# Two image layers on one core: mirrored rows formed in the second stage, planes kept channel by channel, q through DRAM, v in plain float, stage one in another order

## The chip, the cores and the metric

The kernel runs on the 8 NeuronCores of one Trainium2 chip. Each core computes one of the 8 images of the batch; the cores exchange nothing. The time is the device time of the slowest core in microseconds (us).

## What is computed

Each core holds x as 128 channels by 128 x 128 pixels in float32. Two layers follow each other:

```
layer 0: e = depthwise 3x3 conv(x + position) + conv_b
         xf = layernorm over channels(e); q = relu(Wq xf), k = relu(Wk xf), v = Wv xf      (8 heads of 16)
         out = (q (k^T v)) / (q . sum k);   x1 = proj_w out + proj_b + x
layer 1: q, k, v = W_qkv x1;   attn = softmax(scale * q k^T) over the 16 channels of a head
         out_s = proj_s (attn v + depthwise 3x3 conv(v))
         out_f = proj_f irfft2( rfft2(x1) * rfft2( ff2 gelu(ff1 x1) ) )
         y = x1 + out_s * sigmoid(gate_fs out_f + b) + out_f * sigmoid(gate_sf out_s + b)
```

## The kernel before

Every engine has a hand-written stream; semaphores join them. The image is cut into 32 steps (`STEPS`) of four rows, 512 pixels each, two steps being a pair. `skewed([(lag, stage), ...])` writes one engine's order: in its turn i it calls each stage for step i - lag, in the order of the list. `done(engine, s, t, ago)` waits until s has counted t + 1 - ago. There are four stages.

- **Stage one** (0 to 219.5 us): DVE runs seven of nine taps of the convolution as a chain of L1083 (`add_tap(n, m)`, pair n, tap m), on top of a seed, the tap that ACT writes (`make_seed`, L846, two buffers of a pair). PE adds one tap, the position part and the centring (`center`, L611 to L614, into bank t % 2), ACT squares and takes the root (`square_up`, L854 and L858), DVE inverts and normalizes (L1129, L1135), PE turns (L623), ACT scales (L865), PE makes k (L632) and q (L639), ACT rectifies both (L871, L876; q into `plane_b`), and PE adds to the context (L645). The tap order in DVE's turn for the odd step of pair n - 1 is: tap 5 of pair n - 1, tap 0 of pair n, tap 6 of pair n - 1. Tap 0 of pair n waits for its seed and for `centered` of the second step of pair n - 2; tap 6 releases `conv0`, for which `center` of pair n - 1 waits.
- **Stage two** (219.5 to 375.5): q is read against the context (`read_out`, L664), divided (DVE L1158 to L1164), turned (L673), split in a high and a low part, projected (L575 to L577), x is added (`add_x`, L1174, from `plane_a`), the sum x1 is stored to DRAM, turned (L690, bank 4), copied twice by ACT (L898, L900), its Gram matrix added (L706), and taken through ff1, gelu and ff2 (`make_s`, L716, bank 6). Turned x1 goes by DMA into `plane_b`, s by DVE (L1180) into `plane_a`. Chunks come in the order `chunk_of`.
- **Stage three** (375.5 to about 589): 32 steps of four channels. DVE folds the upper and the lower half image of each plane into sums and differences (`fold`, L1005 and L1006, for x and for s), PE transforms columns (L728), ACT and DVE split the results (L924 to L927; L1270 to L1273), PE transforms rows (L739, banks 2 to 5), ACT copies two of them (L933, L934), DVE multiplies (L1280), POOL packs the products (L1362 to L1365), PE transforms back (L748, L749) and ACT copies the result into `plane_b` (L940).
- **Stage four** (to 840.5): v = W x1 from a rounded x1 and its low part, both from DRAM; the second convolution on DVE (L1070), inverse columns (L795) of rows that a DMA brings out of `plane_b`, projections, gates, and y. POOL forms the gated sum (L1374, L1377, L1383).

Of the names: `ring` holds 36 buffers of 512 numbers, `ring_r` is the same memory in the rounded type, `bank` is PSUM, 8 banks. L numbers are lines of the kernel before.

## Time and profile before

| | |
|---|---|
| median of 3 runs | 842.75 us (842.03 to 894.75) |
| the profiled execution | 842.03 us, its span 840.5 us |
| spans of the 8 cores | 837.5 to 840.5 us |
| busy over the span | PE 86%, DVE 87%, ACT 52%, POOL 42% |
| mean granted TensorE clock | 0.937 to 0.969 of full |
| DMA | 86.45 MB |

The spans of the cores lie within 3 us, so one core's trace speaks for all. What lies outside the span is 1.5 us. Busy shares are means over four stages that differ, so they have to be read by stage.

### The profile page before, as it was taken

How to read it: one execution, taken by the hardware profiler on the slowest of the kernel's cores; microseconds unless marked ns; L12 is line 12 of the kernel's file. 1: busy time of each engine (PE TensorE's matmuls, PEld its weight loads, DVE VectorE, ACT ScalarE, POOL GpSimd, SP SyncE). 2: the span in 40 equal slices, each digit the busy share in tenths (PEclk: the TensorE clock that was granted, in tenths of full speed). 3: DMA queues.
4: the chain of work that ended last, by engine and by line, in shares of the span. 5: the costliest groups of instructions: out<-in, count | busy, mean ns of one | idle time of the engine just before them, and what ended most of it. 6: DMA issues, size and time to landing. Idle time of an engine off the chain costs nothing.

```text
span 840.5 us, 15956 instructions; the slowest of 8 cores (837.5 to 840.5 us)
## 1 busy us (share of the span) xinstructions
PE 724.3 (86%) x4479; PEld 592.9 (71%) x4479; DVE 731.8 (87%) x1018; ACT 436.3 (52%) x1000; POOL 350.0 (42%) x288
## 2 busy tenths in 40 slices
PE   0489999999799999987989899999888788788775
PEld 0478988888589999976878788888545445454443
DVE  2989999994388888877999999996999999999995
ACT  1157666676265656643444444444755545456333
POOL 1001110110033223213555555565177877779776
PEclk9989999999899999997999999999999999999999
DMA  7881122220034445453000000002645546545233
GB/s 175 203 207 44 47 51 52 51 52 1 1 144 184 177 163 188 164 189 101 2 1 2 1 1 1 2 1 55 195 152 188 187 134 200 168 153 173 88 114 100
DMA packets 61700, 86.45 MB, mean 103 GB/s; under 512 B 6568, under 2 KB 24624, under 8 KB 61616
## 3 DMA queue, kind: packets, MB, share of 16 engines
q1 hardware_dynamic: 57008, 77.05, 28.5%
q0 software_dynamic: 4608, 8.39, 4.2%
q8 instruction: 40, 0.66, 0.3%
q14 instruction: 44, 0.36, 0.2%
HBM read 43.47 MB, written 25.17 MB: 82 GB/s over the span
## 4 chain that ended last, share of the span: by engine, by line
PE 47%; DVE 35%; issue 14%; DMA 2%; ACT 1%; DVEq 1%; SPq 0%; ACTq 0%
DVE ring L1070 12%; DVE ring L1006 6%; PE bank L612 4%; DVE ring L1280 4%; PE bank L664 4%; DVE ring L1005 4%; PE bank L645 3%; PE bank L632 3%; PE bank L614 3%; PE bank L639 3%; PE bank L716 3%; PE bank L575 3%; PE bank L577 3%; PE bank L576 3%; PE bank L706 2%
## 5 line engine op out<-in xcount | busy, mean ns | idle before, releaser
L1070 DVE SCALAR_TENSOR_TENSOR ring<-plane_a,taps,ring 128x1024 f32<-128x1024 f32 x112 | 201.6, 1810 | 6.1 <-ACT ring L965 2.1
L1083 DVE SCALAR_TENSOR_TENSOR ring<-plane_a,taps,ring 128x1024 f32<-128x1024 f32 x105 | 132.8, 1277 | 5.8 <-PE bank L614 3.9
L1350 POOL TENSOR_TENSOR ring_r<-ring,ring_r 128x512 fp32r<-128x512 f32 x31 | 39.9, 1288 | 141.3 <-ACT ring_r L891 141.3
L575 PE MATMUL bank<-ring_r,weights_high 128*128 128x512 f32 x160 | 87.2, 545 | 12.3 <-DVE ring L1308 9.0
L1341 POOL DMA_DIRECT2D ring_r<-in_patches x32 | 17.1, 536 | 168.0 <-PE bank L614 167.1
L728 PE MATMUL bank<-squares,ring 128*128 128x128 f32 x512 | 70.2, 284 | 13.7 <-DVE ring L1273 10.3
L728 PEld LDWEIGHTS bank<-squares,ring 128*128 128x128 f32 x512 | 63.4, 196 | 18.0 <-issue 17.9
L1383 POOL TENSOR_TENSOR ring<-ring 128x512 f32<-128x512 f32 x31 | 66.6, 2150 | 21.9 <-DVE ring L1308 21.9
L739 PE MATMUL bank<-ring,squares 128*128 128x260 f32 x256 | 67.2, 408 | 8.9 <-DVE ring L1280 8.7
L1362 POOL TENSOR_TENSOR ring<-ring 128x260 f32<-128x260 f32 x32 | 25.5, 798 | 110.0 <-DVE ring L1280 110.0
L1374 POOL TENSOR_TENSOR ring<-ring 128x512 f32<-128x512 f32 x31 | 53.6, 1730 | 37.9 <-ACT ring L982 34.4
L812 PE MATMUL bank<-plane_a,mix 128*128 128x512 f32 x64 | 38.1, 680 | 30.5 <-DVE ring L1070 30.5
L576 PE MATMUL bank<-ring_r,weights_low 128*128 128x512 f32 x160 | 63.8, 399 | 0.0
L577 PE MATMUL bank<-ring_r,weights_high 128*128 128x512 f32 x160 | 63.7, 398 | 0.0
L1377 POOL TENSOR_TENSOR ring<-ring 128x512 f32<-128x512 f32 x31 | 60.6, 1955 | 6.6 <-POOL ring L1374 6.6
L739 PEld LDWEIGHTS bank<-ring,squares 128*128 128x128 f32 x256 | 48.4, 199 | 20.1 <-issue 13.5
L989 ACT ACTIVATE ring<-bank 128x512 f32<-128x512 f32 x32 | 19.1, 598 | 75.5 <-PE bank L813 75.5
L575 PEld LDWEIGHTS bank<-ring_r,weights_high 128*128 128x128 f32 x160 | 31.2, 195 | 37.9 <-issue 36.3
L612 PE MATMUL bank<-ring,plane_a 128*128 128x128 f32 x256 | 57.0, 305 | 0.0
L1280 DVE TENSOR_TENSOR ring<-ring,bank 128x260 f32<-128x260 f32 x128 | 45.8, 420 | 7.6 <-ACT ring L934 5.2
L854 ACT ACTIVATE ring<-bank 128x128 f32<-128x128 f32 x128 | 33.6, 277 | 33.2 <-PE bank L614 33.2
L748 PE MATMUL bank<-squares,ring 128*128 128x128 f32 x256 | 50.1, 278 | 0.3
(161 smaller groups left out, 1953.8 us busy)
## 6 DMA issues: line engine op xcount, KB each, us to landing
ring<-x_scratch SPq DMA_DIRECT2D x64, 256.0 KB, 3.4
ring_r<-in_patches POOLq DMA_DIRECT2D x32, 256.0 KB, 3.0
x_scratch<-ring SPq DMA_DIRECT2D x32, 256.0 KB, 2.0
plane_b<-ring SPq DMA_DIRECT2D x32, 256.0 KB, 2.3
x_low_scratch<-ring_r SPq DMA_DIRECT2D x32, 256.0 KB, 2.4
ring_r<-x_low_scratch SPq DMA_DIRECT2D x32, 256.0 KB, 2.7
ring<-plane_b SPq DMA_DIRECT2D x32, 256.0 KB, 2.5
out<-ring SPq DMA_DIRECT2D x32, 256.0 KB, 3.2
```

The lines of the kernel that those rows point to most:

```text
L575: mm(out, left[0], right[1], start=True, stop=False)
L576: mm(out, left[1], right[0], start=False, stop=False)
L577: return mm(out, left[0], right[0], start=False, stop=True)
L612: mm(o, plane_a[:, t * ROWS + k + PE_TAP // 3, PE_TAP % 3:PE_TAP % 3 + W], ring[:, center_tap, 0:128], start=False, stop=False)
L728: last = mm(bank[:, i, k * 128:(k + 1) * 128], flat(slot)[:, k * 128:(k + 1) * 128], square("col_fwd"), start=True, stop=True)
L739: last = mm(bank[:, 2 + i, 0:4 * KW], square(m), ring[:, slot, 0:4 * KW], start=True, stop=True)
L1070: ins = v.scalar_tensor_tensor(out=eight(slots), in0=tap_rows(t // 2, own[m]), scalar=taps[:, own[m]:own[m] + 1], in1=eight(slots if m els ...
L1083: v.scalar_tensor_tensor(out=eight(parts(n)), in0=tap_rows(n, own[m]), scalar=taps0[:, own[m]:own[m] + 1], in1=eight(parts(n) if m else se ...
L1280: last = v.tensor_tensor(ring[:, prod(t, i), 0:4 * KW], ring[:, spec_x(xs), 0:4 * KW], bank[:, ss, 0:4 * KW], ALU.mult)
L1374: g.tensor_tensor(flat(base(t)), flat(out_s(t)), flat(gate_s(t)), ALU.mult).then_inc(pool_chain, 1)
L1377: g.tensor_tensor(flat(base(t)), flat(base(t)), flat(x1_again(t)), ALU.add).then_inc(base_done, 1)
L1383: g.tensor_tensor(flat(y_out(t)), flat(y_out(t)), flat(base(t)), ALU.add).then_inc(y_done, 1)
```

## The change

- Stage two takes its chunks as mirrored pairs from the middle outwards. Of an even step ACT keeps turned x1 and s in buffers (`copy_x1_t` second half, `keep_s`); with the odd step DVE writes their sum straight from the banks to the plane (`pair_x`, `pair_s`) and POOL the difference (`odd_x`, `odd_s`). The last pair is all DVE's. No turned x1 goes by DMA any more, no s is copied by DVE.
- The planes lie channel by channel (`plane_x` in `plane_b`, `plane_s` in `plane_a`), so that columns of stage three read them directly: `fold` is gone.
- q goes to DRAM as it is made and comes back in stage two, and x is loaded again from DRAM for `add_x`, as `plane_a` is overwritten.
- v1 is a plain float matmul (`WHOLE` instead of `SPLIT`); the low part of x1 is neither stored nor loaded, nor x1 rounded by ACT. The rows for the inverse columns are gathered by ACT (`gather_y`) instead of a DMA.
- Stage one: ACT's lags go from 9 and 7 to 7 and 5 while `make_seed` keeps 2; the first step's taps stand ahead of the patch weights; only two of the squares are loaded ahead of x; conv_b and parity come through POOL's queue; the weights are turned behind the second `center` and copied by ACT; the last two q are made behind the last context.

```diff
-            load_rows(slice(ROWS + 1, PIECE + 1), x_in[0])
-            load_vector("conv_b", patch_set)
-            sp.dma_start(parity[:, :], parity_d).then_inc(patch_set, 16)
-            sp.dma_start(squares[:, :, :], squares_d).then_inc(squares_in, 16)
+            sp.dma_start(squares[:, 0:2, :], squares_d[:, 0:2, :]).then_inc(squares_in, 16)
+            load_rows(slice(ROWS + 1, PIECE + 1), x_in[0])
...
+            def load_chunk(t):
+                done(sp, read_made, t, 4)
+                moved(sp, q_stored, chunk_of(t))
+                sp.dma_start(flat(q_in(t)), q_d[chunk_of(t)]).then_inc(q_loaded[t % 4], 16)
+                done(sp, x1_done, t, 4)
+                sp.dma_start(flat(x_in_b(t)), image_rows(x, chunk_of(t))).then_inc(x_reloaded[t % 4], 16)
...
-            skewed([(4, store_x1), (6, save_x1_t), (6, store_x1_low)])
+            skewed([(0, store_q)])
+            skewed([(4, store_x1), (0, after(4, load_chunk))])
...
-            skewed([(2, last_two_at_once(turn_normed)), (0, center), (0, prepare), (3, add_context), (2, make_k), (2, make_q)])
+            skewed([(2, last_two_at_once(turn_normed)), (0, center), (0, turn_weights), (0, prepare), (3, add_context), (2, last_two_at_once(make_k)),
+                    (2, before(STEPS - 2, make_q))])
...
-                mm_split(bank[:, v_bank(t), :], (high("v1"), low("v1")), (rounded(x1_in(t)), rounded(x1_low_in(t)))
-                         ).then_inc(v_made, 1)
+                mm(bank[:, v_bank(t), :], weight("v1"), flat(x1_in(t)), start=True, stop=True).then_inc(v_made, 1)
...
-            skewed([(9, last_two_at_once(scale_shift)), (7, square_up), (2, make_seed), (9, finish_k), (9, finish_q)])
+            skewed([(7, last_two_at_once(scale_shift)), (5, square_up), (6, keep_weights), (2, make_seed), (7, finish_k),
+                    (7, before(STEPS - 2, finish_q))])
...
-            skewed([(1, copy_out), (3, copy_x1_t), (4, make_gelu), (2, round_x1)])
+            skewed([(1, copy_out), (3, copy_x1_t), (5, before_last(keep_s)), (4, make_gelu), (2, round_x1)])
...
+            def pair_x(t):
+                if t % 2:
+                    done(dve, gram_high_done, t)
+                    done(dve, x1_t_kept, min(t, STEPS - 2))
+                    held, new = by_channel(flat(turned_x1(t - 1))), by_row(bank[:, 4, :])
+                    v.tensor_tensor(rows_for(plane_x, t, 0), held, new, ALU.add).then_inc(even_x_done, 1)
+                    if t == STEPS - 1:
+                        v.tensor_tensor(rows_for(plane_x, t, 1), held, new, ALU.subtract).then_inc(last_odd_done, 1)
...
-            skewed([(0, divide), (0, clear_edges), (1, cut_out), (2, add_x), (3, at_end(cut_last_x1)), (4, cut_gram),
-                    (5, save_s), (4, at_end(fold_first_x))])
+            skewed([(0, divide), (1, cut_out), (2, add_x), (3, at_end(cut_last_x1)), (3, pair_x), (3, cut_gram),
+                    (4, at_end(clear_edges)), (5, pair_s)])
...
-            skewed([(0, after(2, fold_up_x)), (0, fold_up_s), (1, split_up_s), (2, multiply), (0, softmax)])
+            skewed([(1, split_up_s), (2, multiply), (0, softmax), (1, at_end(clear_frame))])
...
-            skewed([(3, before_last(cut_x1))])
+            skewed([(3, before_last(cut_x1)), (4, odd_x), (6, odd_s)])
```

Three places show what moved. The first is ACT at the start of stage one; the 128x1024 rows are seeds (x_in2 is the seed of pair 2), the 128x128 rows with the `std` row behind them are `square_up` of one step. Before:

```order
L846 ACTIVATE ring<-plane_a,taps0 128x1024 [waits x_in1]
L846 ACTIVATE ring<-plane_a,taps0 128x1024 [waits x_in2,conv0]
L854 ACTIVATE ring,sumsq<-bank 128x128 [waits centered]
L854 ACTIVATE ring,sumsq<-bank 128x128 x3
L858 ACTIVATE std<-sumsq,eps 128x4 [waits ln_chain]
L854 ACTIVATE ring,sumsq<-bank 128x128 [waits centered]
L854 ACTIVATE ring,sumsq<-bank 128x128 x3
L858 ACTIVATE std<-sumsq,eps 128x4 [waits ln_chain]
L846 ACTIVATE ring<-plane_a,taps0 128x1024 [waits x_in3,conv0]
```

And now:

```order
L883 ACTIVATE ring<-plane_a,taps0 128x1024 [waits x_in1]
L891 ACTIVATE ring,sumsq<-bank 128x128 [waits centered]
L891 ACTIVATE ring,sumsq<-bank 128x128 x3
L895 ACTIVATE std<-sumsq,eps 128x4 [waits ln_chain]
L891 ACTIVATE ring,sumsq<-bank 128x128 [waits centered]
L891 ACTIVATE ring,sumsq<-bank 128x128 x3
L895 ACTIVATE std<-sumsq,eps 128x4 [waits ln_chain]
L921 ACTIVATE weights<-bank 128x1280 [waits pe_ready]
L922 ACTIVATE weights_high<-bank 128x384
L883 ACTIVATE ring<-plane_a,taps0 128x1024 [waits x_in2,conv0]
L902 ACTIVATE ring<-bank,vectors 128x512 [waits normed]
```

The seed of pair 2 stood ahead of the squares of step 0, and now stands behind those of step 1, the second step of pair 0; this distance holds for every later pair.

The second is DVE in stage two, one step. Before:

```order
L1158 TENSOR_SCALAR den<-bank 128x32 [waits read_made]
L1160 RECIPROCAL rden<-den 128x32 [waits small_chain]
L1164 TENSOR_TENSOR ring<-bank,rden 128x512 [waits small_chain,turned]
L1195 TENSOR_TENSOR ring_r<-bank,ring_r 128x512 [waits out_done,projected]
L1174 SCALAR_TENSOR_TENSOR ring<-bank,vectors,plane_a 128x512 [waits projected,x1_low_done,x1_turned,x1_stored0]
L1202 TENSOR_TENSOR ring_r<-ring,ring_r 128x512 [waits gram_high_done,gram_added]
L1180 COPY plane_a<-bank 128x4x128 [waits s_made]
```

And now, in a turn of an even number (in the others the two 128x128x4 rows are missing):

```order
L1206 TENSOR_SCALAR den<-bank 128x32 [waits read_made]
L1208 RECIPROCAL rden<-den 128x32 [waits small_chain]
L1212 TENSOR_TENSOR ring<-bank,rden 128x512 [waits small_chain,turned]
L1255 TENSOR_TENSOR ring_r<-bank,ring_r 128x512 [waits out_done,projected]
L1223 SCALAR_TENSOR_TENSOR ring<-bank,vectors,ring 128x512 [waits projected,x1_low_done,x1_turned,x1_stored0,x_reloaded0]
L1237 TENSOR_TENSOR plane_b<-ring,bank 128x128x4 [waits gram_high_done,x1_t_kept]
L1263 TENSOR_TENSOR ring_r<-bank,ring_r 128x512 [waits gram_high_done,x1_t_kept,gram_added]
L1247 TENSOR_TENSOR plane_a<-ring,bank 128x128x4 [waits s_made,s_kept]
```

The copy of s has gone, every second step has two paired sums, and the cut of the Gram part (the `ring_r` row on `gram_high_done`) reads the bank and stands a step earlier than before.

The third is DVE in stage three, one step. Before:

```order
L1005 TENSOR_TENSOR ring<-plane_b 128x64x4 [waits cols_made]
L1006 TENSOR_TENSOR ring<-plane_b 128x64x4
L1005 TENSOR_TENSOR ring<-plane_a 128x64x4 [waits cols_made]
L1006 TENSOR_TENSOR ring<-plane_a 128x64x4
L1270 COPY ring<-bank 64x260 [waits cols_made,rows_made]
L1271 COPY ring<-bank 64x4x63
L1272 COPY ring<-bank 64x4x63
L1273 COPY ring<-bank 64x260
L1280 TENSOR_TENSOR ring<-ring,bank 128x260 [waits spec_done]
L1280 TENSOR_TENSOR ring<-ring,bank 128x260 x3
```

And now:

```order
L1332 TENSOR_TENSOR ring<-ring,bank 128x260 [waits spec_done]
L1332 TENSOR_TENSOR ring<-ring,bank 128x260 x3
L1322 COPY ring<-bank 64x260 [waits cols_made,rows_made]
L1323 COPY ring<-bank 64x4x63
L1324 COPY ring<-bank 64x4x63
L1325 COPY ring<-bank 64x260
L1332 TENSOR_TENSOR ring<-ring,bank 128x260 [waits spec_done,packed]
```

The four halves of the folds have gone; what is left are the split copies and the products.

## Rows read from the trace of the kernel before

**Rows 1.** busy time by window: PE, PEld, DVE, ACT, POOL, PEclk, DMA share, GB/s

```profile
60.00:200.00 140.00, 139.82 (x1086) 123.92 (x1085) 126.67 (x141) 96.91 (x323) 12.69 (x24) 1.00 0.19 47
...
240.00:360.00 120.00, 120.00 (x892) 111.80 (x892) 99.55 (x184) 72.74 (x133) 34.79 (x27) 1.00 0.48 177
...
400.00:570.00 170.00, 154.67 (x1073) 140.63 (x1073) 167.74 (x326) 77.61 (x192) 93.39 (x105) 0.99 0.00 1
...
620.00:820.00 200.00, 162.99 (x590) 96.80 (x589) 197.29 (x144) 99.84 (x159) 155.32 (x80) 0.94 0.48 154
```

**Rows 2.** timeline, PE in stage one: start us, us, instruction, [idle before <-releaser]

```profile
100.83 0.30 PE L611 MATMUL bank<-ring_r 128*128 128x128 f32 x1
...
108.45 1.06 PE L645 MATMUL bank<-ring 128*128 128x129 f32 x8
...
111.67 0.30 PE L611 MATMUL bank<-ring_r 128*128 128x128 f32 x1
```

**Rows 3.** timeline, DVE and ACT in the same pair of steps

```profile
108.72 2.48 DVE L1083 SCALAR_TENSOR_TENSOR ring<-plane_a,taps,ring 128x1024 f32<-128x1024 f32 x2 [0.39 <-PE bank L614]
...
100.46 1.15 ACT L846 ACTIVATE ring<-plane_a,taps 128x1024 f32<-128x1024 f32 x1 [1.00 <-DVE ring L1083]
...
108.77 0.28 ACT L854 ACTIVATE ring<-bank 128x128 f32<-128x128 f32 x1 [1.40 <-PE bank L614]
...
110.00 0.30 ACT L858 ACTIVATE std<-sumsq,eps 128x4 f32<-128x4 f32 x1
```

**Rows 4.** timeline, PE over one step of stage three

```profile
452.18 1.06 PE L728 MATMUL bank<-squares,ring 128*128 128x128 f32 x8
453.46 1.13 PE L728 MATMUL bank<-squares,ring 128*128 128x128 f32 x8 [0.22 <-DVE ring L1273]
454.92 1.99 PE L739 MATMUL bank<-ring,squares 128*128 128x260 f32 x8 [0.33 <-DVE ring L1280]
456.75 0.38 PE L748 MATMUL bank<-squares,ring 128*128 128x128 f32 x2
...
458.53 1.06 PE L728 MATMUL bank<-squares,ring 128*128 128x128 f32 x8
```

**Rows 5.** timeline, ACT, DVE and PE in the start of stage one

```profile
7.55 0.72 ACT L840 ACTIVATE ring<-plane_a,taps 128x512 f32<-128x512 f32 x1 [4.77 <-DMA plane_a<-in_x]
...
18.11 11.69 DVE L1098 SCALAR_TENSOR_TENSOR ring<-plane_a,taps,ring 128x512 f32<-128x512 f32 x14
...
25.16 3.01 PE L586 MATMUL bank<-squares,plane_b 128*128 128x128 f32 x13 [8.17 <-DMA taps<-in_L_conv_W_dw]
...
44.97 0.45 PE L611 MATMUL bank<-ring_r 128*128 128x128 f32 x1 [2.82 <-DVE ring L1083]
...
57.47 0.30 PE L611 MATMUL bank<-ring_r 128*128 128x128 f32 x1 [0.69 <-DVE ring L1083]
```

**Rows 6.** timeline, PE in stage four: the same matmul after equal waits

```profile
656.90 1.10 PE L812 MATMUL bank<-plane_a,mix 128*128 128x512 f32 x2 [2.20 <-DVE ring L1070]
...
687.12 2.04 PE L812 MATMUL bank<-plane_a,mix 128*128 128x512 f32 x2 [2.20 <-DVE ring L1070]
```

**Rows 7.** groups by line: busy us, mean ns of one, idle before and releaser

```profile
L1180 DVE COPY plane_a<-bank 128x512 f32<-128x512 f32 x32 | 22.2, 692 | 9.0 <-PE bank L716 8.8
...
L940 ACT ACTIVATE plane_b<-bank 128x512 f32<-128x512 f32 x32 | 19.1, 597 | 33.6 <-PE bank L749 33.6
L976 ACT ACTIVATE ring_r<-bank 128x512 fp32r<-128x512 f32 x32 | 19.1, 597 | 6.8 <-PE bank L795 6.6
```

**Rows 8.** timeline, DVE: a half fold with POOL idle and with POOL busy

```profile
381.20 0.61 DVE L1005 TENSOR_TENSOR ring<-plane_b 128x256 f32<-128x256 f32 x1
...
391.23 1.10 DVE L1005 TENSOR_TENSOR ring<-plane_a 128x256 f32<-128x256 f32 x1
```

**Rows 9.** one line each: ns min/median/max, first and last start us

```profile
L728 PE MATMUL bank<-squares,ring x512: 273/275/552, 375.5 to 576.7; 128*128 128x128 f32 x171
...
L1070 DVE SCALAR_TENSOR_TENSOR ring<-plane_a,taps,ring x112: 1269/1706/2323, 588.9 to 822.8; 128x1024 f32<-128x1024 f32 x112
```

More of the change, by code:

```diff
@@ L404, in conv_seq_kernel @@
         conv1 = stage("conv1")
+        y_gathered = stage("y_gathered")
         outf_turned = stage("outf_turned")
@@ L506, in _ @@
                 sp.dma_start(nat[:, i, :], w[name]).then_inc(loads, 16)
+            sp.dma_start(squares[:, 2:, :], squares_d[:, 2:, :]).then_inc(loads, 16)
             sp.dma_start(head_of[:, :], head_of_d).then_inc(loads, 16)
@@ L722, in columns @@
             def columns(t):
-                for i, (slot, folded, split) in enumerate(((fold_x(t), folded_x, split_x), (fold_s(t), folded_s, split_s))):
-                    done(pe, folded, t)
-                    done(pe, split, t, 1)
-                    for k in range(4):
-                        last = mm(bank[:, i, k * 128:(k + 1) * 128], flat(slot)[:, k * 128:(k + 1) * 128],
-                                  square("col_fwd"), start=True, stop=True)
+                if t == 0:
+                    done(pe, even_x_done, STEPS // 2 - 1)
+                    done(pe, odd_x_done, STEPS // 2 - 2)
+                    pe.wait_ge(last_odd_done, 1)
+                done(pe, split_x, t, 1)
+                for k in range(4):
+                    mm(bank[:, 0, k * 128:(k + 1) * 128], plane_x[:, t * GROUP + k, :],
+                       square("col_fwd"), start=True, stop=True)
+                if t == 0:
+                    done(pe, even_s_done, STEPS // 2 - 1)
+                    done(pe, odd_s_done, STEPS // 2 - 2)
+                    pe.wait_ge(last_odd_done, 2)
+                done(pe, split_s, t, 1)
+                for k in range(4):
+                    last = mm(bank[:, 1, k * 128:(k + 1) * 128], plane_s[:, t * GROUP + k, :],
+                              square("col_fwd"), start=True, stop=True)
                 last.then_inc(cols_made, 1)
@@ L787, in columns_back @@
             def columns_back(t):
-                moved(pe, y_staged, t)
+                done(pe, y_gathered, t)
                 if t == 0:
@@ L965, in make_last_taps_v, with gather_y @@
                 op(eight(convs_v(n)), tap_rows(n, j), ACT.Copy, scale=taps1[:, j:j + 1]).then_inc(seeded_v, 1)
-            skewed([(0, exponents), (0, split), (0, round_first_x1),
+            skewed([(0, exponents), (0, split),
                     (1, at_end(lambda: save_v(0), lambda: save_v(1))), (1, copy_spec),
                     (2, at_end(lambda: save_v(2), lambda: make_last_taps_v(0))),
-                    (3, at_end(lambda: save_v(3), lambda: round_x1_in(4), lambda: round_x1_in(5))), (3, copy_back)])
+                    (3, at_end(lambda: save_v(3))), (3, copy_back)])
+            def gather_y(t):
+                if t == 0:
+                    all_done(act, back_done)
+                done(act, outf_turned, t, 2)
+                rows = inverse[:, :, t * ROWS:(t + 1) * ROWS, :].rearrange("p g r c -> p r g c")
+                op(ring[:, y_in(t), :].rearrange("p (r g c) -> p r g c", r=ROWS, c=GROUP), rows, ACT.Copy).then_inc(y_gathered, 1)
             def copy_outf(t):
@@ L1037, in _, with make_patches @@
-            last.then_inc(patch_chain, 1)
+            def make_patches():
+                dve.wait_ge(squares_in, 16)
+                v.tensor_scalar(ring[:, center_tap, 0:128], square("center"), taps0[:, PE_TAP:PE_TAP + 1], None, ALU.mult)
+                dve.wait_ge(patch_made, 1)
+                v.tensor_copy(ring_r[:, patch_w, 0:128], bank[:, 7, 384:512]).then_inc(patch_chain, 1)
+                dve.wait_ge(patch_chain, 3)
+                for g in (1, 3):
+                    some = slice(g * QUAD, (g + 1) * QUAD)
+                    last = v.tensor_tensor(ring_r[some, patch_w, 0:128], bank[some, 7, 384:512],
+                                           ring_r[some, patch_w, 0:128].bitcast(F32), ALU.subtract)
+                last.then_inc(patch_chain, 1)
```

264 lines of the change are left out of this document (143 added, 121 removed).

## The prediction

> **What bounds the kernel now.** I read the busy time in windows first, one from the middle of each stage [rows 1], then in each stage the chain that closes its loop. The windows say: PE fills stage one (139.82 of 140 us) and stage two (120.00 of 120); DVE fills stage three (167.74 of 170) and stage four (197.29 of 200), where PE has room.
>
> Stage one needs a closer look, as a full PE hides that DVE is in its loop. `center` of one pair begins at 100.83, of the next at 111.67: a pair takes 10.84 us [rows 2]. Within it both `center` of the pair are done at 108.45 (7.62 later). DVE had waited for `centered` with tap 0 of the pair that comes two later; it starts that tap at 108.72 (0.27 later) and runs it and tap 6 in 2.48, to 111.20; `center` follows 0.47 later [rows 2, 3]. 7.62 + 0.27 + 2.48 + 0.47 = 10.84. The loop is closed to the last tenth: whatever is put between the second `center` and that tap lengthens every pair. The seed which tap 0 needs is no part of it now: ACT wrote it at 100.46, right when `conv0` released it, some 7 us before its use [rows 3].
>
> In stage three a step is 6.35 us (452.18 to 458.53) [rows 4]. PE's own work in it is four parts. Going back is 16 passes in 1.78 (456.75 to 458.53), so 8 passes take 0.89; the two column parts are 8 passes each, 1.78 together; rows take 1.83 (454.92 to 456.75). That sums to 5.39; the other 0.96 are waits for DVE's split and products.
>
> **The change, part by part.**
>
> *Head of stage one.* DVE's 14 taps of the first two steps start at 18.11, behind the patch weights, and last 11.69, or 0.835 each [rows 5]. The first seven now need only the first rows of x (the seed of the first step is written at 7.55 and takes 0.72), so they end near 14.2; patch weights 1.2 more; the second seven to 21.3; then pair 1: taps of 1.2, one normalize of 0.6 and a reciprocal. Tap 0 of pair 2 comes before the end of that chain, and its seed stands behind the copy of the weights: weights cannot be turned before all loads are there (25.16 now, perhaps 24.5), 3.0 for turning, 2 for ACT's copies, 1.15 for the seed: 30.9. Two taps and 0.47: `center` of pair 1 starts near 34 in place of 44.97 [rows 5]. PE has been idle and will come up at the lower clock, as now; the first interval then is about 14.2 against 12.50 (57.47 - 44.97) [rows 5]. At the next pair's `center` 9.3 us are won (48.2 against 57.5). DVE's weight copies are hidden on ACT.
>
> *The loop of stage one.* ACT's lags shrink from 7 to 5 for `square_up`, but `make_seed` keeps 2. So ACT writes the seed of pair n behind the squares of step 2n - 3, the very step whose `center` ends the 7.62 above. Squares start 0.32 after it (108.77), the root ends at 110.30: 1.53. The seed takes 1.15 and DVE follows 0.09 later: 0.32 + 1.53 + 1.15 + 0.09 = 3.09 stands where 0.27 stood [rows 2, 3]. The pair takes 7.62 + 3.09 + 2.48 + 0.47 = 13.66, which is 2.82 more. Nothing frees it: DVE's other work in the pair fits (126.67 of 140 busy now), ACT is not full [rows 1]. It holds from the pair that starts at 48.2 to the last seed, 12 intervals: +33.8. The last pair without a seed runs at PE's own 10.64: -0.2. Behind the waiting tap DVE holds tap 6 and all normalizes; PE waits for these, idle some 3.0 us per pair.
>
> *The clock.* After a 2.20 us wait of PE in stage four the same two matmuls take 1.10 us at the full 2.4 GHz, or 2.04 at 1.2 GHz [rows 6]. Over 620 to 820 the mean granted clock is 0.94, so 12% of 200 us at half speed, or 12 us of work lost, over 13 such waits (one per pair of 15.4 us): 0.92 each. PE is busy 162.99 of 200 there [rows 1], in the new stage one 10.64 of 13.66, much the same. 12 waits x 0.92 = +11, and `center`, which follows each wait, is on the chain. Bounds: the clock never falls (0) or after every wait (about +20).
>
> *Tail of stage one.* The last two q move behind the last context, but still ahead of the small transposes on PE: two of 0.9 leave the chain and fill a wait behind it: 0. The store of q shares SP's queue with the loads of x; the first can land only when those are through, about when ACT wants its buffer again, and ACT has 5 us to spare there: 0, bound +3.
>
> *Stage two.* 892 matmuls of 34 per step make 26.2 steps in 120 us: 4.57 each, all PE's [rows 1]. PE's work is unchanged, so the question is who may pass 4.57. DVE: 99.55/26.2 = 3.80 a step, less 0.69 for the copy of s (L1180) [rows 7], is 3.11; every second step gets two paired sums. At 0.69 each, the row nearest in shape that reads PSUM, it is 4.5 there and 3.8 on average: hidden. ACT: 72.74/26.2 = 2.78 plus 0.60 for `keep_s` = 3.4: hidden; it waits for `make_s` each turn, and still is back in time for the next `copy_out` within 0.3. POOL: 34.79/27 = 1.29 for its cut, plus two differences in two steps: at most 3.5 if they cost 2.2 each. DMA: three transfers of 256 KB a step leave, three come. 0, with bounds 0 to +20 (rival B). The stage ends as now.
>
> The held copies and pairs read PSUM at steps of 512 bytes. The row for it is L940: 597 ns for 512 numbers, the same as L976, which reads in line [rows 7]. The Trainium skill (SBUF — State Buffer, Door 1: The DMA port swizzle) says that PSUM has 8-byte cachelines and "any non-contiguous PSUM access pattern significantly slows down matmuls"; were that so for DVE's reads too, rival B would be the forecast, but ACT's rows show nothing of it.
>
> *Stage three.* A step loses four half folds on DVE, each 0.45 us from start to start when POOL rests and up to 0.95 beside POOL's packing (records of 0.61 and 1.10) [rows 8]. Of the 167.74 us in 26.8 steps, 6.3 each, about 0.45 + 3 x 0.95 = 3.3 go; 3.0 stay, below PE's 5.39; ACT has 77.61/26.8 = 2.9, POOL 93.39/26.8 = 3.5 [rows 1]. What is late next is PE itself: the products of a step are ready about 1 us before PE's next rows.
> Now: first columns 375.5, last group of them begins at 575.2, convolution of stage four at 588.9 [rows 9], so 213.4. After, counted from 375.5: the first columns end at 2.8 (those of s wait for the last paired sums), the second, behind the splits, at 6.5, rows of step 0 at 8.3, the third columns at 10.3, rows of step 1, behind the products of step 0, at 12.9, the fourth columns at 14.7, rows of step 2 at 17.5, the first way back at 19.3; plus 2 for a low clock there, as now. Then 27 x 5.39 = 145.6, and 12.2 from the last columns to the first tap of stage four (the same chain of v, rows, save and seed, 13.7 now, less 1.5 of DVE's waits). 179.1: -34. Bounds -28 to -38.
>
> *Stage four.* DVE is full with the convolution, whose tap took 1.24 us in stage one [rows 3] and has a median of 1.706 here [rows 9]; POOL's three sums are unchanged, so is that. v as two float passes adds 0.2 us a step to a PE with room, and takes ACT's rounding (0.62) off, which `gather_y` (0.60, as L940) puts back. 0, bounds -3 to +3.
>
> **Sum** against the profiled execution (842.03; span 840.5 and 1.5 outside; the median is 0.7 higher): -9.3 + 33.8 - 0.2 + 11 + 0 - 34 + 0 = +1.3, so 843.3; I put 843.
>
> **Rivals.**
> A. *The seed does not bind*: the chain through ACT turns out shorter than I read it, so the pair stays at 10.84 and the head's gain is kept. Then 842.03 - 9.3 - 34 = 799. For it: ACT has 43 of 140 us idle; against: the order of rows and the sum to 10.84.
> B. *DVE's pairs become the bound of stage two*. If a pair costs what two half folds beside POOL do, 2.1 us, DVE needs 3.11 + 2.1 = 5.2 a step against 4.57: 0.63 x 31 = +20, in all 863. The point from which it decides is 1.46 us per pair. Against: L940 and L976, and that half folds beside POOL read both inputs from SBUF [rows 8]. The Trainium skill (SBUF — State Buffer, SBUF: two separate sides) ties this slowdown to DVE work with two SBUF inputs against a GpSimd operation; a pair has one in PSUM, so by that rule POOL's differences cost it nothing, and it stays near 0.7.
> C. *The clock falls after every wait of stage one*: +9, so 852; *after none*: -11, so 832. Both stay within 2%.
> D. *Stage three stays on a chain* of split, copy and products instead of PE: a step of 5.8 is 0.41 x 27 = +11: 854.
>
> **Chances.** Forecast with C's two ends and D: 0.56 (0.55 within 2%), of which most lie between 826 and 858. A with lesser forms of it (a loop of 12.3 or less): 0.22. B, or the high ends of C and D together: 0.22. Two per cent, about what a measurement of this kernel can tell from no change, is 17 us: faster 0.23, same 0.55, slower 0.22. Range 816 to 866: it takes in B and both ends of the clock, and leaves out A's 799 proper.
>
> **What would show it.** In the new profile: `center` of pair 1 near 34 us and pairs 13.7 apart (right) or 10.8 (A); DVE waiting some 3 us per pair for the seed; low clock in spots between 45 and 215; read_out starting near 250; steps of 4.57 in stage two and pair rows of 0.7; steps of 5.4 in stage three, with PE full; stage four of 252. I am wrong if a seed comes before squares, if pairs exceed 1.5, or if stage four moves by more than 3.

## The result: 857.1 us against 842.5, and what the profile after shows

The changed kernel takes 857.11 us (median, 855.15 to 934.91) where the kernel before takes 842.47; the ratio is 1.0168, with a 95% interval of 1.0145 to 1.0191. It is slower by 1.7%, inside the two per cent and inside the range, 14 us above the forecast. The profiled execution took 857.27 us, its span 855.7, on core 7; the spans of the eight cores go from 842.7 to 855.7, much wider than before. In some executions two or more cores, and in all of e1, e3 and e4 below the cores 4 to 7, showed a lower granted clock than the others and took longer: those executions are left out of the ratios, and of these three kernels only the cores 0 to 3 are compared.

Windows of core 7, one from the middle of each stage, with the columns of [rows 1]:

```profile
140.00:222.00 82.00, 65.35 (x508) 57.77 (x507) 60.06 (x66) 44.76 (x153) 6.34 (x12) 1.00 0.27 78
300.00:400.00 100.00, 99.05 (x725) 90.15 (x724) 79.08 (x151) 66.08 (x130) 54.42 (x43) 1.00 0.57 168
440.00:600.00 160.00, 158.77 (x1177) 150.73 (x1178) 96.65 (x254) 84.98 (x213) 84.23 (x121) 1.00 0.01 1
640.00:840.00 200.00, 163.41 (x568) 91.39 (x568) 197.19 (x145) 104.29 (x165) 163.60 (x81) 0.96 0.32 97
```

PE, full in stage one before, is now idle for a fifth of it (65.35 of 82). DVE, full in stage three before, has room, and PE is full there. Stage four is as it was.

The span is taken apart at six starts: `center` of pair 2, of pair 14, of pair 15 (the last), the first `read_out`, the first columns, and the first tap of stage four. In us:

| stretch | before, core 1 | after, core 7 | difference | forecast |
|---|---|---|---|---|
| start to `center` of pair 2 | 57.47 | 47.60 | -9.9 | -9.3 |
| 12 pairs, to `center` of pair 14 | 130.3 | 179.8 | +49.5 | +33.8 and +11 |
| last pair, and to first `read_out` | 10.63, 21.09 | 10.62, 21.24 | +0.1 | -0.2 |
| stage two, to first columns | 155.96 | 167.33 | +11.4 | 0 |
| stage three, to first tap of v | 213.4 | 180.3 | -33.1 | -34 |
| stage four, to the end | 251.6 | 248.8 | -2.8 | 0 |

The differences sum to +15.2, as the spans do (855.7 - 840.5). Each column is one core, the one with the longest span. Over all eight cores stage two took 156.0 to 157.8 us before and 163.9 to 167.3 after (medians 157.2 and 165.1, so +8), stage three 212.3 to 213.4 and 177.2 to 180.3, stage four 249.4 to 251.6 and 248.8 to 249.9.

**Stage one.** The timeline of PE, ACT and DVE over one pair (start us, us, instruction, idle before and its releaser), which answers to [rows 2, 3]:

```profile
186.53 0.30 PE L633 MATMUL bank<-ring_r 128*128 128x128 f32 x1 [2.75 <-DVE ring L1129]
...
194.15 1.06 PE L669 MATMUL bank<-ring 128*128 128x129 f32 x8
194.47 0.28 ACT L891 ACTIVATE ring<-bank 128x128 f32<-128x128 f32 x1 [1.40 <-PE bank L636]
...
195.70 0.30 ACT L895 ACTIVATE std<-sumsq,eps 128x4 f32<-128x4 f32 x1
195.91 1.13 ACT L883 ACTIVATE ring<-plane_a,taps 128x1024 f32<-128x1024 f32 x1
...
197.21 2.48 DVE L1129 SCALAR_TENSOR_TENSOR ring<-plane_a,taps,ring 128x1024 f32<-128x1024 f32 x2 [3.17 <-ACT ring L883]
...
200.16 0.30 PE L633 MATMUL bank<-ring_r 128*128 128x128 f32 x1 [2.76 <-DVE ring L1129]
```

Both `center` of the pair are done at 194.15 (7.62 after the pair's begin); the squares start at 194.47, the seed (L883) comes right behind the root, and DVE takes it at 197.21: 3.06 where 0.27 stood in [rows 2, 3]. Tap 0 and tap 6 take until 199.70, `center` follows 0.46 later. 13.63 us for the pair.

The first of the twelve pairs are longer still. Their intervals on core 7 are 18.84, 16.41, 17.12, 16.69, 15.25, then 13.66 and 13.63; on core 4 they are 18.73, 16.01, 14.01, then 13.63. The windows of both cores over the same 45 us:

```profile
core 7: us, PE busy (x) PEld busy (x) DVE busy (x) ACT busy (x) POOL busy (x), PEclk, DMA share, GB/s
85.00:130.00 45.00, 38.25 (x244) 34.44 (x243) 25.93 (x29) 21.85 (x75) 3.17 (x6) 0.84 0.23 66
...
core 4: us, PE busy (x) PEld busy (x) DVE busy (x) ACT busy (x) POOL busy (x), PEclk, DMA share, GB/s
85.00:130.00 45.00, 36.35 (x283) 32.04 (x282) 33.35 (x38) 25.29 (x87) 3.71 (x7) 1.00 0.26 77
```

Core 7 has a mean granted clock of 0.84, so part of the time at 1.2 GHz, and core 4 has 1.00 with the same waits. PE is busy for longer and does less (244 matmuls against 283). The twelve pairs took 179.8 us on core 7 and 171.4 on core 4: that is 8.4 of the 13 us by which the spans of the two differ; another 3.4 are in stage two.

**Stage two.** Groups by line in it (busy us, mean ns of one, idle before, releaser):

```profile
L1423 POOL TENSOR_TENSOR plane_b<-ring 128x512 f32<-128x512 f32 x15 | 19.3, 1287 | 0.0
...
L947 ACT ACTIVATE ring_r<-bank 128x512 fp32r<-128x512 f32 x32 | 19.1, 597 | 47.8 <-PE bank L735 45.8 <-PE bank L719 2.0
...
L1237 DVE TENSOR_TENSOR plane_b<-ring,bank 128x512 f32<-128x512 f32 x16 | 11.0, 688 | 17.3 <-ACT ring L950 15.8 <-ACT ring_r L947 1.5
...
L1247 DVE TENSOR_TENSOR plane_a<-ring,bank 128x512 f32<-128x512 f32 x16 | 10.9, 679 | 3.2 <-PE bank L745 3.2
```

A paired sum costs 0.69 us, as the copy in [rows 7] does, and a difference on POOL 1.29; busy time is no trouble. The row to see is L947: ACT sits idle 45.8 us for the Gram product of the step two earlier (L735), the kept copy (L950) stands behind it, DVE's pair (L1237) waits for that one, and the cut of the Gram part stands behind the pair. (ACT keeps turned x1 and s of both steps of a pair, not only of the even one, as POOL's difference reads both from the buffers.) In the middle of the stage the chain of an odd step looks like this on core 7:

```profile
343.75 0.60 PE L719 MATMUL bank<-squares,ring 128*128 128x128 f32 x4
...
345.62 0.60 ACT L947 ACTIVATE ring_r<-bank 128x512 fp32r<-128x512 f32 x1 [1.49 <-PE bank L735]
...
347.41 0.68 DVE L1263 TENSOR_TENSOR ring_r<-bank,ring_r 128x512 fp32r<-128x512 f32 x1
...
348.45 0.63 PE L719 MATMUL bank<-squares,ring 128*128 128x128 f32 x4
```

The turn ends at 344.35, the first copy starts 1.27 later, the cut ends at 348.09 and the next turn starts at 348.45. The step takes 4.70. At the end of the stage, where nothing else is left for PE, PE waits for the chain openly:

```profile
410.80 0.60 ACT L947 ACTIVATE ring_r<-bank 128x512 fp32r<-128x512 f32 x1 [1.02 <-PE bank L735]
...
411.29 0.59 ACT L950 ACTIVATE ring<-bank 128x512 f32<-128x512 f32 x1
...
411.99 0.69 DVE L1237 TENSOR_TENSOR plane_b<-ring,bank 128x512 f32<-128x512 f32 x1 [0.69 <-ACT ring L950]
...
412.59 0.68 DVE L1263 TENSOR_TENSOR ring_r<-bank,ring_r 128x512 fp32r<-128x512 f32 x1
...
413.64 0.63 PE L719 MATMUL bank<-squares,ring 128*128 128x128 f32 x4 [1.26 <-DVE ring_r L1263]
```

PE may not turn the next x1 into bank 4 (L719) until four readers have gone over the bank one by one. And the waits of PE and ACT over the stage (total us, times, longest):

```profile
ACT ring_r L947 <- PE bank L735: 45.8, 30, 2.2
...
PE bank L692 <- DMA ring<-q_scratch: 3.5, 3, 2.6
...
PE bank L719 <- DVE ring_r L1263: 2.7, 2, 1.4
```

The 11.4 us are 3.8 in the first seven steps (27.0 before, 30.8 after; but core 7 of the kernel before took 28.8 there, so part of it is the difference between cores), 2.8 in the 24 steps that follow (109.8 before; in 112.6 steps of 4.58 take turns with steps of 4.72, and two last 5.1 and 5.3), and 4.8 from the last `read_out` to the first columns (19.2, now 24.0).

**Stage three.** The timeline of PE over a step, to be set beside [rows 4]:

```profile
502.44 1.06 PE L759 MATMUL bank<-squares,plane_b 128*128 128x128 f32 x8
...
503.34 1.06 PE L767 MATMUL bank<-squares,plane_a 128*128 128x128 f32 x8
...
504.23 1.92 PE L778 MATMUL bank<-ring,squares 128*128 128x260 f32 x8
505.99 0.39 PE L787 MATMUL bank<-squares,ring 128*128 128x128 f32 x2
...
507.77 1.06 PE L759 MATMUL bank<-squares,plane_b 128*128 128x128 f32 x8
```

5.33 us, with no wait in it. **Stage four**'s tap, as in [rows 9]:

```profile
L1116 DVE SCALAR_TENSOR_TENSOR ring<-plane_a,taps,ring x112: 1269/1692/2377, 606.9 to 838.0; 128x1024 f32<-128x1024 f32 x112
```

### The profile page after: what moved, and what is told of

Same layout as the page of the kernel before. It is cut to its first block, busy times and chain, and to the rows that moved or that the text cites. A ratio compares the mean times of both kernels' runs of the same rounds, so it can differ in the third digit from the quotient of the medians.

```text
span 855.7 us, 15868 instructions; the slowest of 8 cores (842.7 to 855.7 us)
## 1 busy us (share of the span) xinstructions
PE 730.5 (85%) x4447; PEld 595.0 (70%) x4447; DVE 628.2 (73%) x893; ACT 447.2 (52%) x1032; POOL 370.1 (43%) x320
## 4 chain that ended last, share of the span: by engine, by line
PE 56%; DVE 21%; issue 15%; ACT 5%; DMA 2%; DVEq 1%; POOL 0%; ACTq 0%; SPq 0%; POOLq 0%
DVE ring L1116 14%; PE bank L778 7%; PE bank L634 4%; PE bank L636 4%; PE bank L692 4%; PE bank L767 3%; PE bank L759 3%; PE bank L788 3%; PE bank L787 3%; DVE ring L1129 3%; PE bank L745 3%; PE bank L592 2%; PE bank L669 2%; PE bank L656 2%; PE bank L594 2%
## 5 line engine op out<-in xcount | busy, mean ns | idle before, releaser
L891 ACT ACTIVATE ring<-bank 128x128 f32<-128x128 f32 x128 | 33.8, 278 | 101.2 <-PE bank L636 101.2
L633 PE MATMUL bank<-ring_r 128*128 128x128 f32 x128 | 43.1, 337 | 48.5 <-DVE ring L1129 40.2
L1455 POOL TENSOR_TENSOR ring<-ring 128x512 f32<-128x512 f32 x31 | 58.5, 1888 | 35.6 <-ACT ring L1039 31.8
L1464 POOL TENSOR_TENSOR ring<-ring 128x512 f32<-128x512 f32 x31 | 66.7, 2153 | 16.5 <-DVE ring L1368 16.5
L592 PE MATMUL bank<-ring_r,weights_high 128*128 128x512 f32 x128 | 63.2, 494 | 11.9 <-DVE ring L1368 10.5
L1332 DVE TENSOR_TENSOR ring<-ring,bank 128x260 f32<-128x260 f32 x128 | 45.8, 420 | 33.1 <-ACT ring L992 33.1
L633 PEld LDWEIGHTS bank<-ring_r 128*128 128x128 f32 x128 | 28.1, 220 | 51.8 <-issue 51.8
L634 PE MATMUL bank<-ring,plane_a 128*128 128x128 f32 x256 | 64.1, 337 | 0.0
L778 PE MATMUL bank<-ring,squares 128*128 128x260 f32 x256 | 62.9, 389 | 1.4 <-DVE ring L1332 1.4
L1458 POOL TENSOR_TENSOR ring<-ring 128x512 f32<-128x512 f32 x31 | 60.9, 1964 | 6.6 <-POOL ring L1455 6.6
L849 PE MATMUL bank<-plane_a,mix 128*128 128x512 f32 x64 | 35.0, 629 | 27.4 <-DVE ring L1116 27.4
L636 PE MATMUL bank<-squares,ring 128*128 128x128 f32 x256 | 56.4, 307 | 0.0
L593 PE MATMUL bank<-ring_r,weights_low 128*128 128x512 f32 x128 | 50.7, 396 | 0.0
L594 PE MATMUL bank<-ring_r,weights_high 128*128 128x512 f32 x128 | 50.6, 395 | 0.0
L832 PEld LDWEIGHTS bank<-squares,ring 128*128 128x128 f32 x256 | 33.5, 197 | 24.3 <-issue 24.2
```

The costliest lines, as they stand in the source:

```text
L592: mm(out, left[0], right[1], start=True, stop=False)
L593: mm(out, left[1], right[0], start=False, stop=False)
L594: return mm(out, left[0], right[0], start=False, stop=True)
L633: mm(o, rounded(patch(t))[:, k * 128:(k + 1) * 128], ring_r[:, patch_w, 0:128], start=True, stop=False)
L634: mm(o, plane_a[:, t * ROWS + k + PE_TAP // 3, PE_TAP % 3:PE_TAP % 3 + W], ring[:, center_tap, 0:128], start=False, stop=False)
L636: last = mm(o, flat(part(t))[:, k * 128:(k + 1) * 128], square("center"), start=False, stop=True)
```

## The experiments

Eight runs. Each kernel is the changed one with the edit shown, but for e2, which starts from the kernel before.

### e1: the seed ahead of the squares

```diff
-            skewed([(7, last_two_at_once(scale_shift)), (5, square_up), (6, keep_weights), (2, make_seed), (7, finish_k),
+            skewed([(2, make_seed), (7, last_two_at_once(scale_shift)), (5, square_up), (6, keep_weights), (7, finish_k),
```

> The changed kernel with one move: in ACT's turn the seed stands ahead of the scale and the squares, so behind the squares of step 2n - 4 and not of 2n - 3. Theory (the seed behind the squares is what lengthens every pair of stage one): pairs go from 13.63 back to 10.84 us, and with the waits the low clock of the early pairs goes. From the center of pair 2 to that of pair 14 it took 179.8 us; one interval keeps its 18.8 (DVE waits there for PE's small products for the weights), eleven take 10.84: 138, so -42, in all 857 - 42 = 815 us (810 to 820). Rival 1 (the shorter lags bring squares, inverses and normalizes on a chain of their own): pairs stay above 12.5 us, over 838 us. Rival 2 (the early long pairs are PE's low clock and no wait): pairs 3 to 7 stay at 16 to 17, only the late ones fall to 10.84, about 832 us.

Spans of cores 0 to 3 in the profiled execution: 805.2, 810.2, 806.1 and 808.6 us, where those of the changed kernel are 850.3 to 854.7. Over all its executions they are 805.0 to 813.3, against 842.1 to 855.4 in the three of the changed kernel that count. (The kernel's time, that of the slowest of all eight, is 832.48 us.) Core 0, one pair:

```profile
106.25 0.30 PE L633 MATMUL bank<-ring_r 128*128 128x128 f32 x1
...
112.01 1.14 ACT L883 ACTIVATE ring<-plane_a,taps 128x1024 f32<-128x1024 f32 x1
...
114.14 2.48 DVE L1129 SCALAR_TENSOR_TENSOR ring<-plane_a,taps,ring 128x1024 f32<-128x1024 f32 x2 [0.39 <-PE bank L636]
...
117.08 0.30 PE L633 MATMUL bank<-ring_r 128*128 128x128 f32 x1
```

and its window over ten pairs:

```profile
75.00:190.00 115.00, 114.99 (x896) 102.14 (x895) 106.08 (x118) 79.72 (x262) 10.58 (x20) 1.00 0.33 97
```

The pair is back at 10.83, the seed is written a microsecond before DVE wants it, DVE's tap again waits only for `centered` (L636), PE is full and the clock 1.00. The twelve pairs take 138.1 to 138.9 us. The 138 expected is met partly by luck: the interval behind pair 2 is 17.2 to 17.4 and not 18.8 (e3 deals with it), and the one behind it is 12.4 to 13.1 and not 10.84. Both rivals fall: no other chain holds the pair, and the low clock of the early pairs went with the waits, but for these two intervals, in which core 0 has mean granted clocks of 0.90 and 0.87. The spans fell by more than the 42 us expected, since the interval from pair 1 to pair 2, which stands ahead of the twelve, fell too: from 14.5 to 15.7 us down to 12.4 to 12.8.

### e2: the kernel before, with a late seed

```diff
-            skewed([(9, last_two_at_once(scale_shift)), (7, square_up), (2, make_seed), (9, finish_k), (9, finish_q)])
+            skewed([(9, last_two_at_once(scale_shift)), (7, square_up), (4, make_seed), (9, finish_k), (9, finish_q)])
```

> The kernel before with one move: the lag of the seed in ACT's turns goes from 2 to 4, so that it stands behind the squares of step 2n - 3, as in the changed kernel; all else is as before. Theory: pairs of 10.84 us become 7.62 + 3.09 + 2.48 + 0.47 = 13.66, 12 or 13 of them, +34 to +37, and the low clock behind the new waits adds 0 to 15: 876 to 894 us, 885 as a point. Rival (the order of the seed is not it, the pair of 13.63 comes from the other changes of stage one, as q's stores or the shorter lags of the squares): pairs stay at 10.84, 842 us within 5.

887.65 us; the ratio to the kernel before is 1.0545 (1.0513 to 1.0578). Core 0, one pair:

```profile
155.65 0.30 PE L611 MATMUL bank<-ring_r 128*128 128x128 f32 x1 [2.75 <-DVE ring L1083]
...
163.58 0.28 ACT L854 ACTIVATE ring<-bank 128x128 f32<-128x128 f32 x1 [1.40 <-PE bank L614]
165.02 1.13 ACT L846 ACTIVATE ring<-plane_a,taps 128x1024 f32<-128x1024 f32 x1
166.32 2.48 DVE L1083 SCALAR_TENSOR_TENSOR ring<-plane_a,taps,ring 128x1024 f32<-128x1024 f32 x2 [2.83 <-ACT ring L846]
...
169.27 0.30 PE L611 MATMUL bank<-ring_r 128*128 128x128 f32 x1 [2.75 <-DVE ring L1083]
```

One number in a table of lags makes the longer pair in a kernel that has nothing else of the change: 13.62 us, and twelve pairs of 165.4 in place of 130.3 on cores 0 and 3 (165.3 to 171.5 on the others), so 35 of the 49.5 us that the changed kernel lost there on core 7. With e1 this shows the seed's place both ways. The low clock came here too, but elsewhere: cores 0 and 3 have two intervals of 15 behind pair 1 and then 13.63 throughout, cores 6 and 7 have one of 16.5 and one of 15.2 in the middle of the stage and two more at its end.

### e3: the weight block two turns later

In turn 6 DVE takes four small results of PE; the timeline of the changed kernel, core 7:

```profile
57.58 0.39 PE L619 MATMUL bank<-weights,plane_b 128*128 128x128 f32 x2
...
58.07 0.16 DVE L1100 COPY scale_col<-bank 128x1 f32<-128x1 f32 x1 [7.88 <-PE bank L619]
```

```diff
-                if t == 6:
+                if t == 8:
                     dve.wait_ge(pe_ready, 2)
```

> The changed kernel with DVE's second block of weight work in turn 8 in place of turn 6, so that it no longer waits there 7.9 us for PE's small products behind the second center of pair 2. Theory (that wait is on the path once, as the taps of pair 3 stand behind it): the interval from the center of pair 2 to that of pair 3, 18.84 us, falls to about 15.2, in all -3.6: 853.5 us. Rival (the seed of pair 3, written at 59.7, would have held DVE anyway): the interval falls by under 1 us, 857.

The interval from pair 2 to pair 3 is 15.25, 15.37, 16.64 and 15.22 us on cores 0 to 3, where the changed kernel has 18.84, 19.0, 18.85 and 20.22: 3.6 less on cores 0 and 1, as expected, and 2.2 and 5.0 less on cores 2 and 3, where the clock of the interval differs too. The low clock moved: core 0 has 13.63 right behind that interval and then 14.01, 16.35, 16.69 and 15.24. The twelve pairs took 168.8 to 173.0 us on these cores, where the unchanged kernel took 171.7 to 179.7 in its two profiles, so more went than the 3.6, in pairs with a low clock; how much of that is due to the edit can't be told from one profile. The kernel's time, 866.44 us, is set by the cores 4 to 7 and can't be held against the expected 853.5.

### e4: the kept copy ahead of the rounded one

```diff
-                done(act, gram_added, t, 2)
-                op(rounded(gram_parts(t)), bank[:, 4, :], ACT.Copy).then_inc(gram_high_done, 1)
                 if t < STEPS - 1:
                     done(act, odd_x_done, t // 2, 2)
                     op(by_channel(flat(turned_x1(t))), by_row(bank[:, 4, :]), ACT.Copy).then_inc(x1_t_kept, 1)
+                done(act, gram_added, t, 2)
+                op(rounded(gram_parts(t)), bank[:, 4, :], ACT.Copy).then_inc(gram_high_done, 1)
```

> The changed kernel with ACT's two copies of turned x1 exchanged: the copy that is kept for the pair goes first, the rounded one, which must wait for the Gram product of the step two earlier, behind it. Theory (stage two is long because bank 4 is held in a chain: Gram product, rounded copy, kept copy, paired sum, cut, next turn): the kept copy fills ACT's wait of 1.5 us, the step of a pair goes from 4.72 back to 4.58 (-2), and PE's waits of 1.3 us for the cut in the last three steps go (-3 to -4): stage two from 169.1 to about 163.5, in all 851.5 us. Rival (the excess is q and x coming late from DRAM, and the ramp): stage two stays within 1.5 us of 169, in all 856 to 858.

Stage two takes 161.5, 160.7, 160.9 and 161.1 us on cores 0 to 3, against 165.0, 165.0, 165.2 and 166.8: 3.5 to 5.7 less, nearer to the theory's end than to the rival's. (The 169.1 of the expectation is not the stage as the table above counts it, 167.33. The kernel's time, 872.49 us, is again set by the cores 4 to 7.) The timeline of core 1 over a pair's odd step, where L948 is the kept copy and L950 the rounded one:

```profile
312.61 0.60 ACT L948 ACTIVATE ring<-bank 128x512 f32<-128x512 f32 x1 [0.41 <-PE bank L719]
...
313.73 0.60 ACT L950 ACTIVATE ring_r<-bank 128x512 fp32r<-128x512 f32 x1 [0.52 <-PE bank L735]
314.50 0.69 DVE L1237 TENSOR_TENSOR plane_b<-ring,bank 128x512 f32<-128x512 f32 x1 [0.74 <-ACT ring_r L950]
315.11 0.69 DVE L1263 TENSOR_TENSOR ring_r<-bank,ring_r 128x512 fp32r<-128x512 f32 x1
...
316.43 0.60 PE L719 MATMUL bank<-squares,ring 128*128 128x128 f32 x4
```

The kept copy starts about 0.15 after the turn ends, and the cut is over at 315.8, 0.63 before L719. On core 1 the 24 steps take 109.76 us, the very number of the kernel before: the 4.72 of the pair steps was this chain. The first seven steps take 28.4, and the end of the stage 22.6. I had expected -3 to -4 from the last steps; 1.4 came, and PE still waits 1.5 us there for the cut, where it had waited 2.7.

### e5 and e6: the rest of stage two

e6 loads q on SP ahead of the store of x1, one turn earlier than x:

```diff
                 sp.dma_start(flat(q_in(t)), q_d[chunk_of(t)]).then_inc(q_loaded[t % 4], 16)
+
+            def load_x_again(t):
+
                 done(sp, x1_done, t, 4)
...
-            skewed([(4, store_x1), (0, after(4, load_chunk))])
+            skewed([(0, after(4, load_chunk)), (5, store_x1), (1, after(4, load_x_again))])
```

> The changed kernel with one edit: on SP the load of q stands ahead of the store of x1 and no longer behind a wait for an x1 one step older; the load of x keeps its place. Theory (PE's waits for q are due to SP's order): stage two from 165.0 to about 163.5 on cores 0 to 3, no core with waits of 0.4 to 0.7 us in single steps (core 7 had 167.3), in all 854 to 855 us. Rival (q is late because DRAM traffic is, or only at the start): stage two within 0.5 us of 165.0, 857.

855.17 us. Stage two takes 162.8 to 163.1 us on all eight cores, where the changed kernel has 163.9 to 167.3 (and 164.1 to 167.0 in e8): PE had waited 1.5 to 3.5 us for q on the eight cores of the changed kernel, and waits for it no more on any: those waits were due to SP's order. Whether the spread between cores was due to it alone is not shown, as in e4, where q has its old place and PE waits 1.5 to 1.9 for it, the eight cores agree within 0.8 us too (160.7 to 161.5). The whole is 2 us from where it was, as expected, under pairs with a low clock that differ by more than that (twelve pairs took 171.4 to 181.7).

e5 has e6, e4 and on ACT gelu and the rounding of x1 ahead of the copy of s:

```diff
-            skewed([(1, copy_out), (3, copy_x1_t), (5, before_last(keep_s)), (4, make_gelu), (2, round_x1)])
+            skewed([(1, copy_out), (3, copy_x1_t), (4, make_gelu), (2, round_x1), (5, before_last(keep_s))])
```

> The changed kernel with three edits in stage two: the two copies of turned x1 exchanged on ACT, gelu and the rounding of x1 ahead of the copy of s, and on SP the load of q ahead of the store of x1, one turn earlier than the load of x. The exchange alone brought stage two (first read of q to first columns) on cores 0 to 3 from 165.0 to 161.0. Theory: gelu no longer stands behind the copy of s in the last steps (-1.5), q no longer comes late (-1.6 for the first wait, 1 to 2 more on the slowest core): 158 to 159.5, in all 857 - 7 = 850 us. Rival (the rest of the excess is the low clock of the ramp and the last pair's four half planes): 160.5 to 161.5, 853.

852.37 us, ratio 1.0116 (1.0094 to 1.0138); stage two 159.2 to 159.4 us on all eight cores. On core 7 the first seven steps take 27.5, the next 24 109.76, the end 22.1. The stage is the theory's (158 to 159.5), the whole 2 us above its 850. So the exchange and q's place give 4 and 2, as alone, and the order of gelu hardly anything (22.6 to 22.1, where 1.5 was expected). What stays against the kernel before, 156.0 to 157.8 on its eight cores, is mostly 2.9 at the end of the stage (19.2 before). PE's waits there sum to 3.4 us, where they were 1.1: it still waits 1.8 for the cut, 0.8 for a paired sum of s and 0.8 for copies by ACT. No run took these away, so this part is read and not tested.

### e7 and e8: all edits, and the changed kernel again

> The changed kernel with all edits that helped: the seed ahead of the squares, the weight block in turn 8, and the three edits of stage two. On the cores without a low clock at the end the seed alone gave spans of 807 (805 to 810). Theory: -4 for the exchanged copies, -2 to -3 for gelu and q, -5 for the weight block (the third interval of stage one, 17.2, goes to about 12): spans of 795 to 798 there, 798 us in all, ratio 0.947 to the kernel before. Rival (the gains overlap: DVE or PE becomes the bound of stage one ahead of the weight block, or the low clock comes back): 803 or more.

801.62 us, 800.57 to 803.27; the ratio to the kernel before is 0.9515 (0.9498 to 0.9533). This version beats both. It lies between the theory's 798 and the rival's 803 or more: the edit of the weight block gave what was expected (the third interval is 11.6, about 12 expected), and what is missing is named below for the core with the longest span. Windows of core 7 in stages one and two:

```profile
60.00:190.00 130.00, 126.92 (x982) 112.17 (x981) 116.26 (x130) 90.66 (x299) 11.63 (x22) 1.00 0.31 96
230.00:330.00 100.00, 99.74 (x741) 92.65 (x740) 81.90 (x154) 72.51 (x132) 54.34 (x43) 1.00 0.60 177
```

The twelve pairs take 130.8 us on six of the cores (130.3 before), 131.9 and 134.1 on the other two. There one early pair is longer, on core 7 by 3.3; its timeline:

```profile
61.94 0.60 ACT L918 ACTIVATE ring<-bank 128x512 f32<-128x512 f32 x1 [5.14 <-DMA q_scratch<-ring]
...
63.55 1.13 PE L660 MATMUL bank<-weights,ring 128*128 128x128 f32 x8 [3.08 <-ACT ring L906]
```

ACT waits for a store of q, as SP issues the first ones behind the last loads of x, and PE waits 3.1 us for what ACT has queued behind it. Stage two takes 159.2 to 161.1 us, stage three 177.2 to 178.9.

> The changed kernel as it is, for its stage lengths and times beside the others on one chip: 855 to 859 us, spans of 843 to 856, stage two 164 to 167.5 us, pairs of 13.63 us in the steady part of stage one, and between two and seven early pairs of 15 to 17 us.

857.04 us, ratio 1.0172 (1.0156 to 1.0188), so the result stands when it is run again. Twelve pairs took 171.4 to 179.5 us there, and core 7, which had 179.8 in the first profile, had 178.2, core 6 had 171.4 and 171.6 in both.

## Why the prediction was right, and where it was not

The measured time lies inside the range and within two per cent of the kernel before, as forecast; but the forecast was no change to speak of (843 against 842.5), and 14.6 us came. By the table the misses of the terms are -0.6 in the head, +4.7 in the twelve pairs, +0.3 behind them, +11.4 in stage two, +0.9 in stage three and -2.8 in stage four, together 13.9. One step failed outright, one wait was not seen, and one term had about the right size with a wrong picture behind it.

- **Head, -9.3: measured -9.9.** `center` of pair 1 came at 31.9 us (34 forecast; 31.7 to 35.8 over the cores) and of pair 2 at 47.6 (48.2). The interval between them is 15.7, not 14.2. DVE waits for the seed in it as well (2.83 us at 44.65 on core 7), and in e1 it is 12.4 to 12.8: the seed's place costs its 2.8 thirteen times, and the forecast of the loop counts twelve. That `center` of pair 1 came 2 us early made up for it; why it did was not tested.
- **The loop of stage one, +33.8: right, and shown both ways.** The pair is 13.63 (13.66 forecast), by the same four terms; e1 takes it away, e2 puts it into the kernel before. Rival A is gone.
- **One wait of the head's changes was not seen.** The weights are turned later on PE, and DVE's second block of weight work then waits for PE's small products behind the second `center` of pair 2, where the taps of pair 3 stand behind it: 3.6 us, measured by e3 on cores 0 and 1. It belongs in the term of the head; the chart of DVE's order had shown the block, and I counted its work and not its wait.
- **The clock, +11: 12.4 on core 7 by difference (49.5, less twelve times 2.79, less 3.6), with a wrong picture.** I had read a cost of 0.92 behind each of twelve waits. In fact most pairs with a wait of 2.75 keep the full clock (0 us), and early ones, two to five on a core and mostly in a row, have mean granted clocks of 0.75 to 0.90 and cost up to 3.5 each. On core 4 the same term is 4. Rows 6 showed that equal waits can be followed by either clock; a mean of 200 us hid that these come in runs. The size was near by luck of the core; the bounds (0 to 20) held.
- **Last pair and tail, -0.2: measured +0.1.** The last pair, without a seed, took 10.63 before too, so there was nothing to win. No wait for a store of q shows on the changed kernel's core 7; with a faster loop one does (e7), as the bound of +3 had it.
- **Stage two, 0: wrong, +11.4, inside its bounds of 0 to +20 but not by the rival that they came from.** The failed step is "who may pass 4.57": I summed the busy time of each engine, found each below 4.57, and called it hidden. The sums were right (0.69 per pair, 1.29 per difference), rival B falls, and so does its cost. What was missed is order. Four readers of bank 4 (rounded copy, kept copy, pair, cut) follow each other, and the first starts 1.1 us later than the bank allows, as it waits for the Gram product of an older step: about 4 us (e4). q's load stands on SP behind a wait for an x1: 4 us on core 7, about 2 on most others (167.3, or 165, to 163; e6). The other 3 or so are the end of the stage (e5 leaves them), and I had written "the stage ends as now"; what causes them was not tested. Most of the 11.4 is that of the slowest core: by the medians of the eight cores it is 8.
- **Stage three, -34: measured -33.1,** with core 7 the slowest of the eight; by the medians (212.4 and 178.1) it is -34.3. PE is the bound with steps of 5.33 (5.39 forecast), rival D is gone.
- **Stage four, 0: measured -2.8,** within its bounds, and -1.5 by the medians of the eight cores (250.9 and 249.4); the tap's median went from 1.706 to 1.692.

Rival B asked what a pair costs beside POOL. The pairs of x (L1237) took 686 to 690 ns, but on cores 1, 4 and 7 none of them ran beside a POOL instruction, and those of s (L1247) did for at most 0.41 us, so they don't answer it. The row that does is DVE's division, of the same size and also with one input in PSUM, which ran beside POOL in all but a few of its 32 steps:

```profile
L1212 DVE TENSOR_TENSOR ring<-bank,rden x32: 691/692/692, 261.6 to 405.8; 128x512 f32<-128x512 f32 x32
```

It took the same time with and without POOL. The Trainium skill (SBUF — State Buffer, SBUF: two separate sides) names, of DVE's work outside its two-port modes, only that with two SBUF inputs as contending with GpSimd; this row agrees. Its sentence on non-contiguous PSUM access (SBUF — State Buffer, Door 1: The DMA port swizzle) speaks of matmuls; for reads by DVE and ACT at steps of 512 bytes the rows show no cost (688 ns by DVE and 591 to 603 by ACT for 512 numbers, against 688 and 597 in line).

Two things stay open. Why the low clock comes in runs, why mostly in the early pairs, and why some cores have less of it (4 and 6 in the first profile of the changed kernel, 1 and 6 in e8), no run here tells; what is shown is that in stage one it goes with the waits, as e1 has none of it past its fourth interval. And the 13 us between the changed kernel's fastest and slowest core would need that answer to be forecast.

## What to carry to other kernels

In a loop over several engines the place of an instruction in its engine's order matters more than the engine's busy share: a change of lags from 7 to 5 that leaves one stage's lag alone moves that stage behind others, and every row of the chain must be walked again. Where a buffer or a bank passes through several readers, write the chain from fill to refill with each wait of its first reader, even if every engine on it has room. If one edit in a large change costs what another wins, look for it by undoing single lines: here one line moved took the spans of four cores, in the profiled executions, from 850 to 855 us down to 805 to 810, and four more edits made the ratio 0.9515.
